# The residual stream kept with features on the partitions, low parts on GpSimd, first transfers reordered

## The edit

The host now also passes x with features on the partitions (XT, 1 MB a core), and passes x and the adjacency with the partition index first. The stream is kept in XT through the layers:

- Before each attention product VectorE casts XT to its high part and GpSimd subtracts for the low part, with no transpose and no PSUM. The same holds for the products of the masked layers.
- In L0, VectorE normalises in one pass (subtract the mean, multiply by the inverse deviation) into Z, TensorE transposes Z (pe_transpose_z), and ScalarE applies gamma and beta as per-partition scale and bias on the way into XT (act_x1).
- In L1 the softmax weights are scaled on GpSimd before they are transposed, the product comes out with features on the partitions, and VectorE adds it with the bias to XT. In L2, VectorE adds the attention output and its bias to XT (dve_x3), with no transpose back.
- In L3 the stream is transposed back once a pair (pe_rows_x), with the last bias row added on the way into X, and the final sum is as before.
- The adjacency comes in two transfers (two graphs first), its clip and first logarithm are split alike, the clip moves to VectorE, the gate products of L1 move behind the second item's keys, and the second pair of XT comes before the rest of the adjacency. X itself, which only the residual of L0 reads, comes behind the row constants (now 517 numbers, before 1541), and the late weights come last, in two parts. The logarithm for L2 moves from item 0 to item 1.
- The high and low parts have two buffers each. The output of attention always goes to bank_d.

```diff
-        def pe_transpose_x(pe, n):
-            if n == 0:
-                pe.wait_ge(load_small, 16)
-                pe.wait_ge(load_x0, 16)
-            elif layer_of(n) == 0:
-                pe.wait_ge(load_x, 16)
-            else:
-                pe.wait_ge(x24_done, 2 * pair_of(n) + 2)
-            wait(pe, k_done, n)
-            wait(pe, mxt_lo, 2 * (n - MASKED_AFTER))
-            transpose_pair(bank_a, pair_of(n)).then_inc(xt_ready, 1)
...
-        def pe_transpose_out(pe, n, js):
-            pe.wait_ge(ot_copied, upto(pair_of(n), js))
-            if n < LAST:
-                pe_wait_bank_c(pe, n)
-            for j in js:
-                for m in range(KT):
-                    mm = nc.tensor.transpose(out_bank(n, j)[:, j * D + m * P:j * D + (m + 1) * P],
-                                             oT[:, m, j * N:(j + 1) * N], ident)
-                mm.then_inc(out_ready, 1)
 
         def pe_gates(pe, f):
...
+        def pe_transpose_z(pe, m):
+
             t = m + MASKED_AFTER
...
-                pe.wait_ge(at_done, 2 * ITEMS)
-            for j in js:
-                mm = transpose_pair(x_bank(m, j), pair_of(m), (j,))
-                mm.then_inc(mxt_ready, 1)
+            pe.wait_ge(z_done, 2 * m + 2)
+            pe.wait_ge(k_done, min(t + 1, ITEMS))
+            wait(pe, mpt_done, 2 * m)
+            for k in range(KT):
+                for j in range(2):
+                    mm = nc.tensor.transpose(bank_a[:, k * PN + j * N:k * PN + (j + 1) * N], Z[:, j, k * P:(k + 1) * P],
+                                             ident)
+            mm.then_inc(zt_ready, 1)
+
+        def pe_rows_x(pe, m):
+
+            t = m + MASKED_AFTER
+            pe.wait_ge(x3_done, 2 * pair_of(m) + 2)
+            pe.wait_ge(k_done, min(t + 1, ITEMS))
+            pe.wait_ge(mpt_done, 2 * min(m, LAST - 2))
+            for j in range(2):
+                for k in range(KT):
+                    mm = nc.tensor.transpose(bank_a[:, j * D + k * P:j * D + (k + 1) * P],
+                                             XT[:, pair_of(m), k, j * N:(j + 1) * N], ident)
+            mm.then_inc(rowx_ready, 1)
...
         @block.tensor
...
-            pe_warm(pe, 6)
-            for t in range(-1, LAST):
+            pe_warm(pe, 8)
+            pe_keys(pe, 0)
+            pe_queries(pe, 0)
+            pe_values(pe, 0)
+            for t in range(0, LAST):
                 m = t - MASKED_AFTER
-                x_early = t in (0, 1)
-                if exists(t):
-                    pe_scores(pe, t, 0)
-                    if layer_of(t) == 1:
-                        pe_spread_gate(pe, t)
+                pe_scores(pe, t, 0)
+                if layer_of(t) == 1:
+                    pe_spread_gate(pe, t)
                 if exists(m - 1):
                     pe_masked_transpose(pe, m - 1, BOTH)
                 if t == 1:
                     pe_attend(pe, 0, 0)
                 if exists(t - 1):
                     pe_transpose_att(pe, t - 1, 1)
-                if x_early:
-                    pe_transpose_x(pe, t + 1)
+                if exists(m - 1):
+                    pe_masked_attend(pe, m - 1)
+                if exists(m):
+                    if layer_of(m) == 0:
+                        pe_transpose_z(pe, m)
+                    else:
+                        pe_rows_x(pe, m)
+                pe_scores(pe, t, 1)
+                if exists(t - 1):
+                    pe_attend(pe, t - 1, 1)
+                if t == 1:
+                    pe_gates(pe, 1)
+                pe_queries(pe, t + 1)
+                if exists(m):
+                    pe_masked_values(pe, m, BOTH)
+                if exists(t - 1) and layer_of(t - 1) == 0:
+                    pe_project_out(pe, t - 1)
+                pe_keys(pe, t + 1)
                 if t == 0:
                     pe_gates(pe, 0)
-                if exists(m - 1):
-                    pe_masked_attend(pe, m - 1, BOTH)
-                if exists(m):
-                    pe_masked_transpose_x(pe, m, BOTH)
-                if exists(t):
-                    pe_scores(pe, t, 1)
-                if not x_early:
-                    pe_transpose_x(pe, t + 1)
-                    if t == -1:
-                        pe_warm(pe, 2)
-                if exists(t - 1):
-                    pe_attend(pe, t - 1, 1)
-                if exists(m):
-                    pe_masked_values(pe, m, BOTH)
-                if t == 1:
-                    pe_gates(pe, 1)
-                if t == -1:
-                    pe_keys(pe, 0)
...
+        def act_x1(act, m):
+
+            act.wait_ge(zt_ready, m + 1)
+            for k in range(KT):
+                nc.scalar.activation(XT[:, m, k, :], bank_a[:, k * PN:(k + 1) * PN], ACT.Identity,
+                                     bias=bcol[:, B_BETA, k:k + 1], scale=bcol[:, B_GAMMA, k:k + 1]).then_inc(x1_done, 1)
 
...
             nc.scalar.copy(probT[:, m % 2, part, :], src[:, part, :]).then_inc(mpt_done, len(js))
 
-        def act_logs(act, f):
-
+        def act_logs(act, f, part):
+
+            pairs = slice(0, 2) if part == 0 else slice(2, G)
             if f == 0:
                 act.wait_ge(const_set, 4)
-                act.wait_ge(clipped, 1)
-                nc.scalar.activation(log_adj[:, 0], adj_clip[:, :, :], ACT.Ln, bias=zero_col[:, :]).then_inc(log_done, 1)
+                act.wait_ge(clipped, part + 1)
+                nc.scalar.activation(log_adj[:, 0, pairs], adj_clip[:, pairs, :], ACT.Ln, bias=zero_col[:, :])\
...
+        def dve_clip(dve, part):
+
+            dve.wait_ge(load_adj[part], 16)
+            graphs = slice(0, 2) if part == 0 else slice(2, G)
+            nc.vector.tensor_scalar(adj_clip[:, graphs, :], ADJ[:, graphs, :], ADJ_MIN, None, ALU.max).then_inc(clipped, 1)
 
...
+        def dve_high_x(dve, n):
+            wait_source(dve, n)
+            wait(dve, v_ready, n - 1)
+            nc.vector.tensor_copy(xT_hi[:, n % 2], XT[:, pair_of(n)]).then_inc(x_hi, 1)
...
+        def dve_normalise(dve, n):
+
             dve.wait_ge(mv_done, 2 * n + 2)
+            dve.wait_ge(rstd_done, n + 1)
+            wait(dve, zt_ready, n)
             for j in range(2):
-                nc.vector.scalar_tensor_tensor(yres[:, j, :], yres[:, j, :], mv[:, j, 0:1], rows[:, R_GAMMA, :],
-                                               ALU.subtract, ALU.mult).then_inc(z_done, 1)
-
-        def dve_norm(dve, n):
-            dve.wait_ge(z_done, 2 * n + 2)
-            dve.wait_ge(rstd_done, n + 1)
-            for j in range(2):
-                nc.vector.scalar_tensor_tensor(X[:, 2 * n + j, :], yres[:, j, :], rstd[:, j, :], rows[:, R_BETA, :],
-                                               ALU.mult, ALU.add).then_inc(x1_done, 1)
-
-        def dve_add_out(dve, n, js):
-
-            dve.wait_ge(out_ready, upto(n, js))
-            dve.wait_ge(xb_done, n + 1)
-            first = 2 * pair_of(n) + js[0]
-            xp = X[:, first:first + len(js), :]
-            nc.vector.tensor_tensor(xp, out_bank(n, js[0])[:, span(js, D)].rearrange("p (j d) -> p j d", j=len(js)), xp,
-                                    ALU.add).then_inc(x3_done, len(js))
-
-        def dve_masked_low_x(dve, m, js):
-            dve.wait_ge(mxt_hi, upto(m, js))
-            part = span(js, N)
-            nc.vector.tensor_tensor(mxT_lo[:, :, part],
-                                    x_bank(m, js[0])[:, :].rearrange("p (k n) -> p k n", k=KT)[:, :, part],
-                                    mxT_hi[:, :, part].bitcast(FP32), ALU.subtract).then_inc(mxt_lo, len(js))
+                nc.vector.tensor_scalar(Z[:, j, :], yres[:, j, :], mv[:, j, 0:1], rstd[:, j, :], ALU.subtract, ALU.mult)\
+                    .then_inc(z_done, 1)
+
+        def dve_x3(dve, n):
+
+            dve.wait_ge(pv_ready, 2 * n + 2)
+            src = bank_d[:, :].rearrange("p (j m n) -> p m j n", j=2, m=KT)
+            for k in range(KT):
+                xk = XT[:, pair_of(n), k, :].rearrange("p (j n) -> p j n", j=2)
+                nc.vector.scalar_tensor_tensor(xk, src[:, k], bcol[:, B_V2, k:k + 1], xk, ALU.add, ALU.add)\
+                    .then_inc(x3_done, 1)
+
+        def dve_rows_x(dve, m):
+
+            dve.wait_ge(rowx_ready, pair_of(m) + 1)
+            dve.wait_ge(load_rows, 16)
+            first = 2 * pair_of(m)
+            nc.vector.tensor_tensor(X[:, first:first + 2, :], bank_a[:, :].rearrange("p (j d) -> p j d", j=2),
+                                    rows[:, R_FINAL, :].unsqueeze(1).broadcast_to([P, 2, D]), ALU.add)\
+                .then_inc(rowx_done, 1)
 
         def dve_masked_high_x(dve, m):
 
-            dve.wait_ge(mxt_ready, upto(m, BOTH))
-            dve.wait_ge(mv_ready, 2 * m)
-            nc.vector.tensor_copy(mxT_hi[:, :, :], x_bank(m, 0)[:, :].rearrange("p (k n) -> p k n", k=KT))\
...
+            if layer_of(m) == 0:
+                for k in range(KT):
+                    xk = XT[:, m, k, :]
```

(122 more changed lines are left out.)

398 lines of the change are left out of this document (180 added, 218 removed).

## The program it belongs to

```python
# L0: attention with a logarithm of the adjacency, output weights, layer norm
q, k, v = (split_heads(x @ W.T + b) for W, b in (Wq, bq), (Wk, bk), (Wv, bv))
attn = softmax(q @ k.T / sqrt(32) + log(clip(adj, 1e-8)))
x = layer_norm(x + (attn @ v) @ Wo.T + bo, gamma, beta)
# L1: masked attention over the projected features
p = x @ fc_w.T + fc_b
s = (p @ q_w.T + q_b) + (p @ k_w.T + k_b).T + (1 - adj) * -1e9
x = softmax(where(s >= 0, s, 0.01 * s)) @ p + x
# L2: attention, gate terms a, c from x, no output weights
attn = softmax(Q @ K.T / sqrt(32) + a[:, None] + c[None, :] + b_g + log(adj + 1e-9))
x = attn @ V + x
# L3: as L1 with its own weights
```

## The kernel as it stood

| engine | busy us | share of the span |
|---|---|---|
| TensorE matmul | 152.7 | 88% |
| TensorE weight load (overlaps) | 125.9 | 73% |
| VectorE | 121.5 | 70% |
| ScalarE | 111.4 | 64% |
| GpSimd | 69.7 | 40% |

### One profiled run, no edit

The page is one execution under the profiler, slowest core; times in us unless marked ns, Lnnn a source line. Parts: engine busy times, 40 slices in busy tenths (PEclk is TensorE's granted clock), DMA queues, the critical chain, the costliest instruction groups (busy, mean ns, idle before and its releaser), DMA issues. The chain is left out here.

```text
span 173.4 us, 3428 instructions; the slowest of 8 cores (169.4 to 173.4 us)
## 1 busy us (share of the span) xinstructions
PE 152.7 (88%) x1132; PEld 125.9 (73%) x1132; DVE 121.5 (70%) x238; ACT 111.4 (64%) x400; POOL 69.7 (40%) x77
## 2 busy tenths in 40 slices
PE   6992599999976999979996999699999999977983
PEld 1781588779954799749974799469976996766761
DVE  0542454795779549987889868977756876968774
ACT  2427509996653875739583696619874987895760
POOL 1035013894378044524362144523452335367300
PEclk9997559885885588888888888888888888888887
DMA  5999710000000000000000000000000000100005
GB/s 134 224 326 260 235 53 0 0 2 6 0 0 0 4 0 0 0 0 6 0 2 0 4 2 0 0 4 2 0 4 0 0 0 4 60 4 4 0 0 181
DMA packets 4369, 6.59 MB, mean 38 GB/s; under 512 B 256, under 2 KB 3456, under 8 KB 4224
## 3 DMA queue, kind: packets, MB, share of 16 engines
q1 hardware_dynamic: 4208, 6.29, 12.3%
q10 hardware_dynamic: 144, 0.08, 0.3%
HBM read 5.32 MB, written 1.05 MB: 37 GB/s over the span
## 5 line engine op out<-in xcount | busy, mean ns | idle before, releaser
L1169 POOL TENSOR_TENSOR att<-att,rsum 128x512 f32<-128x512 f32 (+1 forms) x32 | 34.1, 1064 | 55.9 <-DVE rsum L953 55.9
L702 ACT ACTIVATE att<-att,negmax 128x128 f32<-128x128 f32 x128 | 49.8, 396 | 2.1 <-DVE negmax L945 2.1
L710 ACT COPY attT<-AT 128x1024 f32<-128x1024 f32 x16 | 16.2, 1011 | 15.4 <-PE AT L409 15.4
L702 ACT ACTIVATION_READ_ACCUMULATOR att<-att,negmax 128x1 f32 x128 | 24.8, 193 | 0.0
L393 PE MATMUL SC<-KBD,QT 64*128 64x256 f32 x128 | 22.8, 484 | 0.5 <-DVE att L936 0.4
L409 PE MATMUL AT<-small,att 128*128 128x128 f32 x128 | 19.8, 307 | 1.8 <-POOL att L1169 1.7
L945 DVE TENSOR_REDUCE negmax<-att 128x8 f32<-128x1024 f32 (+1 forms) x17 | 19.5, 1149 | 0.0
L409 PEld LDWEIGHTS AT<-small,att 128*128 128x128 f32 x128 | 16.8, 156 | 3.5 <-POOL att L1169 3.4
L393 PEld LDWEIGHTS SC<-KBD,QT 64*128 64x128 f32 x128 | 13.7, 227 | 5.1 <-issue 3.9
L314 PE MATMUL bank_a<-small,X 128*128 128x128 f32 x56 | 11.5, 343 | 6.6 <-DMA X<-in_x 3.2
L1191 POOL TENSOR_TENSOR X<-X,row_all 128x512 f32<-128x512 f32 (+1 forms) x9 | 10.3, 1150 | 16.4 <-PE bank_a L314 13.4
(11 more groups left out here) (182 smaller groups left out, 375.5 us busy)
## 6 DMA issues: line engine op xcount, KB each, us to landing
w_raw<-in_weights SPq DMA_DIRECT2D x1, 1280.0 KB, 15.7
w_raw<-in_weights SPq DMA_DIRECT2D x4, 256.0 KB, 5.8
row_all<-in_rows SPq DMA_DIRECT2D x1, 770.5 KB, 12.2
X<-in_x SPq DMA_DIRECT2D x1, 768.0 KB, 12.3
out<-X SPq DMA_DIRECT2D x3, 256.0 KB, 2.2
ADJ<-in_adj SPq DMA_DIRECT2D x1, 512.0 KB, 8.6
fc_raw<-in_fc_rev SPq DMA_DIRECT2D x1, 512.0 KB, 11.4
X<-in_x SPq DMA_DIRECT2D x1, 256.0 KB, 3.9
```

The costliest lines, as they stand in the source:

```text
L702: ins = nc.scalar.activation(att[:, j, s, :], att[:, j, s, :], ACT.Exp, bias=negmax[:, j, s:s + 1], accum_out=asum[:, j, s:s + 1])
L710: nc.scalar.copy(attT[:, j, :, :], AT[:, :, :]).then_inc(at_done, 1)
L1169: nc.gpsimd.tensor_tensor(att[:, j, part, :], att[:, j, part, :], rsum[:, j, part].unsqueeze(2).broadcast_to([P, part.stop - part.start, N ...
```

## Forecast, written ahead of the run

The prediction took TensorE to bound the long middle and the order of operations to bound the head. Its sum was 168.75 - 8 (middle) - 5 (head) - 1 (tail) = 154.75, say 155.0 us, range 149.5 to 161.0.

## Measured

Slower: a run takes 0.96% more time than it did.

The changed kernel takes 170.08 us (median, 169.34 to 177.4), the kernel before 168.53 us in the same sessions. The ratio is 1.0096 with a 95% interval of 1.0067 to 1.0124: about 1% slower, where 155 us was forecast. In some executions the cores of one die run at a lower clock and the time is some per cent longer; the medians here include these executions, the ratios and their intervals leave them out.

A forecast was written before the change was run, and what follows sets the result against it.

The forecast's parts named there:

- The change takes away about 8.4 us of TensorE's work: Nearly all in the middle: twelve groups of four transposes go, at about 0.70 us each, 8.4 us of TensorE.
- TensorE bounds the middle, so what is taken from it comes off the time, 8 us: Between 30 and 70 us TensorE was taken as the bound; 8 us counted, dependences keeping a little, shorter waits returning some.
- GpSimd has room for sixteen subtractions: GpSimd takes the subtractions at about 1.26 us each, but loses twelve row additions of 1.3 to 1.4 us and the clip.
- The strongest way to the other side: the low parts stand ahead of the scaling and delay it: Sixteen GpSimd low parts each delay scaled-weight transposes about 1.3 us; with late weights stalling the head, 177 us; slower: 0.04.
- The 0.04 given to "slower": Whole kernel: chance 0.04 that the change makes it slower by over 0.2%, against 0.95 for faster by over 0.2%.
- The head gains 5 us: At the start, second scores come about 6 us sooner; ScalarE's wait for later weights returns some, 5 us net.
- The feared wait for the late weights: In the head, later weights land behind about 0.5 MB more data, so ScalarE's wait for them returns some gain.
- The tail gains 1 us: At the end, one copy, two transposes and one high/low step fewer make it 1 us shorter.

## Looking back

### Why the prediction was wrong

The main cause is the order in which the high and low parts of the stream are made: the casts in VectorE's list of operations, the subtractions in GpSimd's. The changed kernel takes 170.08 us. With only this order changed, in the loop and in the last iteration, and with every one of these subtractions left on its engine, it takes 161.76 us, 8.3 us less (7.9 by the ratios). With all low parts on VectorE and the attention part ahead of the masked one it takes 161.49 us. The kernel before takes about 168.5. So the change in a good order is worth about 4%, and the place of a few short operations in lists that are worked off in order cost all of that and 1% more.

That is 8 of the 15 us between the forecast of 155 us and the measured time. The rest is in two terms of the sum that were too large, the middle and the tail, less a head that gave 3 us more than forecast.

- **"The change takes away about 8.4 us of TensorE's work": right in kind.** Its busy time fell from 137.9 to 131.2 us between two executions with a like clock, by 6.7 us. The price of 0.70 us for a group of four transposes came from the profile at a clock of about 0.8; at the full clock such a group takes 0.60 us, and twelve of them about 7.2.

- **"TensorE bounds the middle, so what is taken from it comes off the time, 8 us": the first step that failed.** It was read from an execution with a granted clock of about 0.8, in which TensorE was busy 17.8 to 19.6 us of 20. In a second profile of the same kernel the clock is 1.00 in most of the middle, TensorE has 1.6 to 3.6 us free in each 20, and VectorE is busy up to 18.3. From the second item's first sum to the last item's, the kernel before took 111.9 us in the first profile and 104.5 in the second. What sets the period at the full clock was not isolated by a run. It is not TensorE's work alone: even the fastest versions have items of 15.5 us in the second attention layer (its last two), and the kernel before had 15.0 and 15.5 there: taking eight transposes an item out gave nothing in those. The middle gained 4.1 to 5.5 us with the low parts on VectorE, not 8, and in the change as made it lost 2.1. The Trainium skill, page "Perfetto Trace Analysis", section "Identifying the Most-Contended Engine", warns that the busy share of the matmul row is no good measure of how close TensorE is to its limit; by that rule, the traces agree: the same 1132 matmuls of the kernel before were busy for 152.7 us in the one profile and 137.9 in the other.

- **"GpSimd has room for sixteen subtractions": the step that cost most.** Its busy time was rightly put low: 69.7 us before and 70.5 after, 42% of the span in both. But a share says nothing of when an operation is due. Before, one subtraction of 0.69 us on VectorE stood between the cast of the stream and the low product of the queries. In the changed kernel VectorE makes the masked layer's cast first, and GpSimd a masked subtraction of 1.4 us ahead of the needed one of 1.27 us. TensorE stood for the needed one five times for 5.6 us in all, and five times for the cast, 2.4 us in all. Taking the attention parts first, with the same engines, took the middle from 106.3 to 101.6 us and the kernel from 167.2 to 161.8 us. The Trainium skill, page "GPSIMD Engine Reference", section "4.1 Engine selection", puts elementwise work with two inputs on VectorE, as GpSimd is about half as fast; by that rule the trace agrees on the speed (1.27 and 1.37 us against 0.69), yet the order alone, on the slower engine, came to 161.76 us, and order and engine together to 161.49 (ratios of 0.9625 and 0.9543, whose intervals overlap). How much the faster engine adds by itself was not measured; how the gain divides between the casts' order and the subtractions' order was not either.

- **"The strongest way to the other side: the low parts stand ahead of the scaling and delay it": right engine, wrong side.** The feared delay did not show: TensorE waited 2.8 us in all for scaled attention weights, in the kernel before as in the changed one. It was the low part that stood behind others. The worst place is in the last iteration, where one subtraction was put behind a scaling that had to wait for its softmax sums: GpSimd stood idle with the input ready, and TensorE waited 4.22 us and then ran 8.4 us at 0.51 of its clock. With that subtraction ahead of the scaling, and nothing else, the kernel took 167.2 us against 170.1 (2.3 us less by the ratios). The 0.04 given to "slower" was too little for a risk that had been seen.

- **"The head gains 5 us": right, and too low.** The second item's first sum comes at 27.65 us instead of 35.44, 7.8 us sooner. The second scores no longer stand behind the gate product: they start at 17.53 us. The feared wait for the late weights did not show in ScalarE's waits of the first 36 us. This was read from traces of all versions, with no run for it alone.

- **"The tail gains 1 us": wrong in sign.** From the last item's first sum to the end of the span the kernel lost 7.3 us (33.57 against 26.28). Of these 2.6 are the last iteration's order. The last transposition of the stream back to rows also stood ahead of the last graph's logits. Putting it behind them, with all low parts on VectorE, made the tail in the trace 1.2 us shorter, but a gain in time is not shown (ratios of 0.9484 and 0.9543, intervals overlap). The best tail is still 3.2 us longer than before. Part of that is the clock, which the forecast did not count: the kernel before, in its second profile, was at 1.00 from 138 to 164 us, and TensorE in the changed kernel was at 0.51 for 8.4 us, 7.2 of them busy. At the full clock that work would take about half, so this is an estimate of up to 3.6 us; with all low parts on VectorE, at 0.50 for 2.8 us, up to 1.3. No run removed the half-clock stretch alone, and the rest of the tail stays open.

- **Two new stages were not priced.** In the changed kernel TensorE waits 3.7 us in all for the softmax weights that GpSimd now scales before their transposition, beside 2.0 us for unscaled ones (2.5 us in the kernel before, all unscaled), and 3.7 us for the values, which ScalarE copies later as the masked exponentials were moved ahead of them (0.4 us in the kernel before). Both waits are there unchanged, within 0.1 us, with all low parts on VectorE. They are likely a part of the gain that is still missing; no version without them was run.

### What to carry to other kernels

When an operation moves to an engine with time to spare, write down its neighbours in that engine's queue and when each is released, and compare with the order in which the consumer wants them; on an engine that works its list off in order, one early wait becomes a wait of everything behind it: here 4.2 us of TensorE for a subtraction whose input had been ready for 2.3 us before GpSimd began it. Price a change to a software pipeline by item milestones (head, period, tail) and not by the busy time it removes: here 6.7 us less work of TensorE came with 8.3 us more idle time. And before calling an engine the bound, look at its granted clock in that execution: the same kernel may have slack in the next one.

### What the runs showed of the hardware

- The same kernel on all eight cores was granted 0.795 to 0.840 of TensorE's clock in one profile (0.81 through most of the middle) and 0.926 to 0.966 in another (1.00 in most stretches), with spans of 169.4 to 173.4 and 162.1 to 166.2 us. The Trainium skill, page "TensorE: Matmul & The Clock Gate", section "Seeing it yourself", tells of a limiter that holds a die at 13/16 of the clock, 0.8125, while three of its cores or more run dense matmuls. The first profile agrees with that figure; the second shows that eight cores with the same work are not always held there. What made the difference was not looked for.
- A TensorE that stood 4.1 us ran the next 8.4 us at 0.51; one that stood 2.15 us ran the next 6.5 us at 0.52. Halving that wait thus left most of the half-clock stretch. The gap alone does not give the length of the stretch: with all low parts on VectorE TensorE stood 2.45 us in the tail and was then at 0.50 for only 2.8 us. The kernel before, whose longest gaps there were 1.3 and 1.4 us, stayed at 1.00.
- A subtraction of 128x512 took 1.27 to 1.37 us on GpSimd and 0.69 to 0.80 on VectorE (means of a group); two passes of 128x256 over rows with gamma and beta (0.858 and 1.040 us on VectorE) became one of 0.493, with gamma and beta on ScalarE at 0.562.
